# The token mixer of the last layer written out tile by tile, its logits three tiles ahead, its weights made before the last attention's first tile, its bias row added by TensorE

**Trace summary.** How to read it: one execution, slowest core, us unless ns; L and a number is a source line. 1 busy time by engine, 2 the same in 40 slices (tenths; PEclk the granted TensorE clock), 3 DMA queues, 4 the chain that set the end, 5 groups by cost and what they waited for, 6 DMA issues and landing times.

```text
span 1002.7 us, 16781 instructions
## 1 busy us (share of the span) xinstructions
PE 914.2 (91%) x5671; PEld 738.7 (74%) x5671; DVE 778.2 (78%) x1608; ACT 598.7 (60%) x1111; POOL 223.0 (22%) x192
## 2 busy tenths in 40 slices
PE   5999999989988888878999999999999999976798
PEld 5998777769976555556668878777689999832467
DVE  3897899858977886854558999999748999698751
ACT  5785688858746444332126888888686877524230
POOL 3001356100012575634000222220000000036600
PEclk9999999999999997878999999999989999989989
DMA  9930323100000000010002122210000000130001
GB/s 194 213 55 2 111 105 105 42 1 2 2 1 1 1 1 1 1 43 1 1 1 69 64 68 101 82 47 8 1 2 1 2 1 2 40 125 0 1 1 42
DMA packets 29409, 38.53 MB, mean 38 GB/s; under 512 B 4672, under 2 KB 25808, under 8 KB 27280
## 3 DMA queue, kind: packets, MB, share of 16 engines
q1 hardware_dynamic: 21024, 29.28, 9.1%
q0 software_dynamic: 8320, 8.39, 5.1%
HBM read 44.87 MB, written 1.18 MB: 46 GB/s over the span
## 4 chain that ended last, share of the span: by engine, by line
PE 62%; DVE 21%; issue 9%; ACT 3%; POOL 2%; DMA 2%; DVEq 0%; ACTq 0%; SPq 0%; POOLq 0%
PE ps L448 22%; PE ps L702 14%; DVE h_parts L861 5%; PE ps L1420 4%; PE ps L318 4%; DVE big L871 4%; DMA adjT<-in_adjT 2%; PE ps L1664 1%; PE ps L422 1%; PE ps L326 1%; DVE stats L272 1%; DVE big L1270 1%; PE ps L381 1%; PE ps L1006 1%; PE ps L1062 1%
## 5 line engine op out<-in xcount | busy, mean ns | idle before, releaser
L448 PE MATMUL ps<-G,big 128*128 128x129 f32 x2048 | 234.5, 275 | 2.2 <-DVE big L574 2.0
L448 PEld LDWEIGHTS ps<-G,big 128*128 128x128 f32 x2048 | 231.1, 192 | 3.4 <-DVE big L574 3.4
L574 DVE SCALAR_TENSOR_TENSOR big<-big,F,adjT 128x512 f32<-128x512 f32 x256 | 184.0, 746 | 30.6 <-PE ps L448 7.6
L702 PE MATMUL ps<-h_parts,w_parts 128*128 128x512 f32 x576 | 163.4, 393 | 7.2 <-DVE h_parts L861 7.1
L510 ACT ACTIVATE big<-ps,KF 128x512 f32<-128x512 f32 x256 | 157.9, 702 | 18.9 <-DVE big L574 14.5
L702 PE MATMUL ps<-hT_parts,w_parts 128*128 128x512 f32 x576 | 163.5, 394 | 0.5 <-PE ps L745 0.5
L871 DVE TENSOR_TENSOR big<-big 128x512 f32<-128x512 f32 x192 | 141.7, 741 | 10.1 <-ACT big L790 7.9
L861 DVE TENSOR_TENSOR h_parts<-big,h_parts 128x512 fp32r<-128x512 f32 x192 | 144.5, 754 | 1.1
L783 ACT CAST h_parts<-big 128x512 fp32r<-128x512 f32 x192 | 118.5, 617 | 36.8 <-DVE big L871 36.6
L790 ACT ACTIVATE big<-ps,b_T 128x512 f32<-128x512 f32 x192 | 130.9, 686 | 15.9 <-PE ps L702 14.9
L702 PEld LDWEIGHTS ps<-h_parts,w_parts 128*128 128x128 f32 x576 | 106.6, 188 | 37.7 <-issue 8.5
(11 more groups left out here) (300 smaller groups left out, 1173.2 us busy)
## 6 DMA issues: line engine op xcount, KB each, us to landing
big<-comb_L SPq DMA_DIRECT2D x14, 1024.0 KB, 4.9
adjT<-in_adjT POOLq DMA_DIRECT2D x8, 1024.0 KB, 32.1
expert_in<-in_L_ffn_W SPq DMA_DIRECT2D x16, 256.0 KB, 5.0
adjT<-in_L_hyinT SPq DMA_DIRECT2D x1, 2336.0 KB, 10.0
expert_in<-in_L_ffn_W SPq DMA_DIRECT2D x16, 128.0 KB, 4.7
x<-in_x SPq DMA_DIRECT2D x4, 256.0 KB, 4.7
adjT<-in_L_hyoutT SPq DMA_DIRECT2D x1, 1024.0 KB, 5.6
out<-x SPq DMA_DIRECT2D x4, 256.0 KB, 2.3
```

The lines of the kernel that those rows point to most:

```text
L448: mm = pe.matmul(ps[:, b0 + i // 2, i % 2 * VC:(i % 2 + 1) * VC], PR[:, j % SLOTS, i * P:(i + 1) * P], G[:, sign, j, :], start=(j == 0 and ...
L574: dve.scalar_tensor_tensor(PR[:, j % SLOTS, :], scaled[:, j % AHEAD, :], F[:, sign, j:j + 1], adjT[:, j, c * 512:(c + 1) * 512], ALU.min i ...
L702: mm = pe.matmul(out, w[p], xs[q], start=flags["first"] and step == 0, stop=flags["first"] and step == 2, skip_group_check=not flags["first"])
```

**Starting point.**

- time, median of 3 runs: 1008.01 us (1005.77 to 1009.27)
- time of the profiled execution: 1004.51 us, span 1002.7 us
- busy in the span: PE, DVE, ACT, POOL: 914.2, 778.2, 598.7, 223.0 us
- attention matmul L448: x2048 in 256 tiles, 234.5 us busy
- attention weighing L574 on DVE: x256, 746 ns each
- from 905 to 943 us: PE, DVE, ACT, POOL busy: 24.57, 30.23, 14.89, 26.47 us; clock 1.00
- from 867 to 887 us: PE, DVE, ACT, POOL busy: 17.44, 13.99, 7.82, 0.33 us; clock 0.83
- reciprocal in the mixer loop, L1792: x16, 203 ns each
- bias row added in the mixer loop, L1772: x16, 688 ns each

**Task.**

```python
def _L3_gnn_ref(inp, adj, W, a, wtrans):
    h = inp @ W
    Wh1 = h @ a[:out_features]
    Wh2 = h @ a[out_features:]
    e = jax.nn.leaky_relu(Wh1 + Wh2.T, negative_slope=ALPHA)
    mask = adj > 0
    attention = jax.nn.softmax(jnp.where(mask, e, NEG_INF), axis=1)
    negative_attention = -jax.nn.softmax(jnp.where(mask, -e, NEG_INF), axis=1)
    h_prime_double = jnp.concatenate([attention @ inp, negative_attention @ inp], axis=1)
    return jax.nn.elu(h_prime_double @ wtrans)

def _L3_ffn_ref(x, ...):
    H, P, G, NS, K = (8, 64, 64, 64, 3)
    fx = (x @ W_fx.T + b_fx).reshape(B, N, H, P).transpose(0, 2, 1, 3)
    xm = (x @ W_x.T + b_x).reshape(B, N, H, P).transpose(0, 2, 1, 3)
    temp = jnp.maximum(temperature, 1e-06)
    sw = jax.nn.softmax((xm @ W_slice.T + b_slice) / temp, axis=-1)
    snorm = sw.sum(2)
    st = jnp.einsum('bhnc,bhng->bhgc', fx, sw) / (snorm + 1e-05)[..., None]
    st = st.transpose(0, 2, 1, 3).reshape(B, G, D_INNER)
    ot = _hydra(st, ...)                      # a small state space mixer over the 64 slices
    ot = ot.reshape(B, G, H, P).transpose(0, 2, 1, 3)
    out = jnp.einsum('bhgc,bhng->bhnc', ot, sw).transpose(0, 2, 1, 3).reshape(B, N, D_INNER)
    return out @ out_w.T + out_b

# before these: three layers more (graph attention, mixture of experts, attention, Mamba-2, SAGE, experts)
x = x + _L3_gnn_ref(_layernorm(x, axis=-1), adj, ...)
x = x + _L3_ffn_ref(_layernorm(x, axis=-1)[None], ...)[0]
```

**Patch.** The loop over groups is written out for all 16 tiles, and the staged copies of `hT` and of the normalized rows go. The logits are made three tiles ahead, in four PSUM banks instead of two. The bias row is split into three bfloat16 parts (rows 0, 32 and 64 of `c_parts`, zeros elsewhere) and added by a second matmul with ones, so that VectorE takes maximum and difference from PSUM. `s_exp` and `s_sw` get three buffers instead of two. The weights are made ahead of the last attention's first tile, in place of 12 warming matmuls, and VectorE finishes them behind tiles 4, 7 and 10 of its first segment. The first three logits are issued right behind the last attention matmul, and the update, normalization and transposition of the last four tiles of rows are worked into the first tiles of the mixer; the square root there is taken by GpSimd. Three memsets go from VectorE to GpSimd. The diff, cut (removed blocks of the mixer's old loop are left out, since the old functions are shown above; add_rows, add_negative and exponential only move to an outer level and take L as an argument):

```diff
-        logit_w = in_adj(SI)
-        logit_c = in_adj(SI)
+        logit_w = expert_in[:, 1168:1168 + SI]
+        logit_c = top[:, :, :, :].rearrange("p r i e -> p (r i e)")[:, 0:SI]
...
-        o5 = 5 * N
+        o5 = 5 * N + 1024
         s_logit = big[:, o5:o5 + 1024].rearrange("p (b n) -> p b n", b=2)
-        s_exp = big[:, o5 + 1024:o5 + 2048].rearrange("p (b n) -> p b n", b=2)
-        s_sw = big[:, o5 + 2048:o5 + 3072].rearrange("p (b n) -> p b n", b=2)
-        s_acc = big[:, o5 + 3072:o5 + 3584]
-        s_hT = big[:, o5 + 3584:o5 + 4096].rearrange("p (i n) -> p i n", n=P)
-        s_h = big[:, o5 + 4096:o5 + 4608].rearrange("p (i d) -> p i d", d=D)
+        s_exp = big[:, o5 + 1024:o5 + 2560].rearrange("p (b n) -> p b n", b=3)
+        s_sw = big[:, o5 + 2560:o5 + 4096].rearrange("p (b n) -> p b n", b=3)
+        s_acc = big[:, o5 + 4096:o5 + 4608]
         h_all = big[:, 4 * N:5 * N].rearrange("p (i d) -> p i d", d=D)
         hz, hy_b, hy_mix = (Gf[0:SG, N + q * SI:N + (q + 1) * SI] for q in range(3))
-        hy_tdA, hy_dec = s_logit[0:SG], s_exp[0:SG]
+        hy_tdA, hy_dec = s_logit[0:SG], s_exp[0:SG, 0:2]
...
+        ones_bf = sb("ones_bf", [P, P], BF16)
+        c_rest = sb("c_rest", [P, SI])
+        c_parts = sb("c_parts", [P, SI], BF16)
...
+        def rooted_by_pool(n, c):
+
+            return n == 4 or n == 7 and c == NG - 1
...
-            if n != 4:
+            if not rooted_by_pool(n, c):
                 dve.wait_ge(S("std"), NG * n + c + 1)
                 dve.reciprocal(rstd[:, tiles], std[:, tiles]).then_inc(S("rstd"), 1)
...
-            warm(pe, 0, 12)
+            if L == "L3":
+                slice_weights_tensor(pe)
+            else:
+                warm(pe, 0, 12)
...
+            if L == "L3":
+                return
             if L == "L0":
                 gates(pe, 0, n + 1, NG - 2, 4 + NG % 2)
                 pe.wait_ge(S("gate_sums"), NG - 2)
-            warm(pe, 4 + (NG - 1) % 2, 40 if L == "L3" else 30)
+            warm(pe, 4 + (NG - 1) % 2, 30)
...
-            if L != "L3":
-                norm_turned(act, n + 1, NG - 2, 4 + (NG - 2) % 2)
+            if L == "L3":
+                return
+            norm_turned(act, n + 1, NG - 2, 4 + (NG - 2) % 2)
             if L == "L0":
                 hT_high(act, n + 1, NG - 2)
-            exponential(NG - 1)
+            exponential(act, L, NG - 1)
             norm_std(act, n + 1, NG - 1)
             norm_scalar(act, n + 1, NG - 1)
...
+                    if L == "L3" and k == SEG0[L] and j in (4, 7, 10):
+                        slice_weights_vector(dve, (j - 4) // 3)
...
             attend(*segments[-1])
-            add_rows(NG - 1)
+            if L == "L3":
+                return
+            add_rows(dve, L, NG - 1)
             if L == "L0":
                 gate_sums(dve, 0, NG - 2, 4 + NG % 2)
-            add_negative(NG - 1)
+            add_negative(dve, L, NG - 1)
...
+        LOGITS = [0, 1, 6, 7]
...
-        def slice_weights_tensor(pe, before_x):
+        def slice_weights_tensor(pe):
 
             pe.wait_ge(S("logits_loaded"), later("logits_loaded", 16 * 5))
-            pe.wait_ge(S("zeros"), 1)
-            pe.wait_ge(S("x_updates"), before_x)
             for h in range(SH):
-                pe.matmul(ps[:, 0, h * SG:(h + 1) * SG], wx_h[:, h, :], ws_T, start=True, stop=True)
+                pe.matmul(ps[:, 4, h * SG:(h + 1) * SG], wx_h[:, h, :], ws_T, start=True, stop=True)
             for h in range(SH):
-                mm = pe.matmul(ps[:, 1, h * SG:(h + 1) * SG], bx_T[:, h:h + 1].to_broadcast([NS, P]), ws_T,
+                mm = pe.matmul(ps[:, 5, h * SG:(h + 1) * SG], bx_T[:, h:h + 1].to_broadcast([NS, P]), ws_T,
                                start=True, stop=True)
             mm.then_inc(S("s_weights"), 1)
-            for w in range(0, SI, 256):
-                mm = pe.matmul(ps[:, 2, w:w + 256], zeros[:, 0:P], zeros[:, 0:256], start=(w == 0), stop=False,
-                               skip_group_check=True)
-            mm.then_inc(S("s_cleared"), 1)
...
         def slice_tensor(pe, n):
             pe.wait_ge(S("s_logit_w"), 2)
...
+            pe.wait_ge(S("s_c_parts"), 5)
+
+            def logits(i):
+                if i % 4 == 0:
+                    hT_ready(pe, n, i // 4)
+                on_tile(pe, "s_sub", i - 4)
+                pe.matmul(ps[:, LOGITS[i % 4], :], hT[:, i * P:(i + 1) * P], logit_w, start=True, stop=False)
+                pe.matmul(ps[:, LOGITS[i % 4], :], ones_bf[:, :], c_parts[:, :], start=False, stop=True)\
                     .then_inc(S("s_logits"), 1)
 
...
+            pe.wait_ge(S("att_pos"), NG)
+            for i in range(3):
+                logits(i)
+            hT_ready(pe, n, NG - 2)
+            for w in range(0, SI, 256):
+                pe.matmul(ps[:, 4, w:w + 256], zeros[:, 0:P], zeros[:, 0:256], start=(w == 0), stop=False,
+                          skip_group_check=True)
+            pe.wait_ge(S("att_neg"), NG)
+            warm(pe, 2, 26)
+            for i in range(NT):
+                if i == 5:
+                    norm_tensor(pe, n, NG - 1, 5)
+                if i + 3 < NT:
+                    logits(i + 3)
+                on_tile(pe, "s_sw", i)
+                pe.matmul(ps[:, 4, :], h_all[:, i, :], s_sw[:, i % 3, :], start=False, stop=False,
+                          skip_group_check=True).then_inc(S("s_A"), 1)
+                on_tile(pe, "s_swT", i - 2)
+                for k in range(4):
+                    mm = pe.transpose(ps[:, 2 + i % 2, k * P:(k + 1) * P], s_sw[:, i % 3, k * P:(k + 1) * P],
+                                      ident[:, :])
+                mm.then_inc(S("s_turned"), 1)
+            pe.wait_ge(S("s_acc"), NT - 1)
+            pe.wait_ge(S("s_zeroed"), 1)
             pe.matmul(ps[:, 5, :], ones[:, :], s_acc, start=True, stop=True).then_inc(S("s_norm"), 1)
...
         def slice_scalar(act, n):
...
+            def exps(i):
+                on_tile(act, "s_sub", i)
+                on_tile(act, "s_sw", i - 3)
+                act.activation(s_exp[:, i % 3, :], s_logit[:, i % 2, :], ACT.Exp).then_inc(S("s_exped"), 1)
+
+            exps(0)
+            exponential(act, "L3", NG - 1)
+            for i in range(NT):
+                if i + 1 < NT:
+                    exps(i + 1)
+                on_tile(act, "s_turned", i)
+                if i == 4:
+                    act.wait_ge(S("x_updates"), need["slice"])
+                act.copy(sw_T[:, :, i * P:(i + 1) * P],
+                         ps[:, 2 + i % 2, :].rearrange("p (k n) -> p k n", k=4)).then_inc(S("s_swT"), 1)
+                if i == 3:
+                    norm_scalar(act, n, NG - 1)
+                if i == 6:
+                    norm_turned(act, n, NG - 1, 5)
...
         def slice_pool(pool, n):
...
+            pool.wait_ge(S("weights_used"), NT * (SEG0["L3"] + 2 * NG))
+            pool.memset(block_o[:, :, :], 0.0).then_inc(S("y_block"), 1)
+            pool.memset(hc_raw[:, :, :], 0.0).then_inc(S("y_clear"), 1)
+            pool.memset(hy_mix, 0.0).then_inc(S("y_clear"), 1)
+            for i in range(NT):
+                if i == 3:
+                    norm_pool(pool, n, NG - 1)
+                on_tile(pool, "s_rec", i)
+                on_tile(pool, "s_turned", i - 3)
+                if i >= 3:
+                    pool.wait_ge(S("s_acc"), max(1, i - 3))
+                pool.tensor_tensor(by_head(s_sw[:, i % 3, :]), by_head(s_exp[:, i % 3, :]),
+                                   heads8(s_rec[:, i % 2, :], P, SG), ALU.mult).then_inc(S("s_sw"), 1)
+                if i:
+                    on_tile(pool, "s_sw", i)
+                    if i > 1:
+                        pool.wait_ge(S("s_acc"), i - 1)
+                    pool.tensor_tensor(s_acc, s_sw[:, 0, :] if i == 1 else s_acc, s_sw[:, i % 3, :], ALU.add)\
+                        .then_inc(S("s_acc"), 1)
...
+        def slice_weights_vector(dve, step):
+            if step == 0:
+                dve.wait_ge(S("logits_loaded"), later("logits_loaded", 16 * 5))
+                dve.tensor_scalar(temp_b, temp_b, 1e-6, None, ALU.max).then_inc(S("s_temp"), 1)
+                dve.memset(ones_bf[:, :], 1.0).then_inc(S("s_c_parts"), 1)
+                dve.memset(c_parts[:, :], 0.0).then_inc(S("s_c_parts"), 1)
+                dve.memset(ones[:, :], 1.0).then_inc(S("s_zeroed"), 1)
+                dve.wait_ge(S("s_temp"), later("s_temp", 1))
+                dve.reciprocal(temp_b, temp_b).then_inc(S("s_temp"), 1)
+            if step == 1:
+                dve.wait_ge(S("s_weights"), later("s_weights", 1))
+                dve.wait_ge(S("s_temp"), later("s_temp", 2))
+                dve.tensor_tensor(by_head(logit_w), by_head(ps[:, 4, :]), heads8(temp_b, P, SG), ALU.mult)\
+                    .then_inc(S("s_logit_w"), 1)
+                dve.tensor_tensor(by_head(logit_c), by_head(ps[:, 5, :]), bs_b.unsqueeze(1).to_broadcast([P, SH, SG]),
```

(138 more changed lines are left out.)

43 lines of the change are left out of this document (4 added, 39 removed).

**After the run.** The edit saved 1.6% of the run time.

The changed kernel takes 991.58 us (median of 4 runs, 985.63 to 993.61) against 1006.89 us (4 runs, 1005.27 to 1009.27) of the kernel before: a ratio of 0.984, 95% interval 0.980 to 0.988. The profiled execution took 991.59 us, its span is 989.8 us, against 1004.51 and 1002.7 us.

What follows compares the result with a forecast made beforehand. Before, VectorE limits the mixer's loop at 3.49 us per tile; after, VectorE (2.75), GpSimd (2.6) and TensorE (about 2.4) come together. Terms -17 - 9 + 3.3 + 2.5 = -20 us give 988 us, range 981 to 996.

Steps and rivals of the forecast that it cites:

- The direction: Whole kernel: faster, chance 0.95; within 0.3%, 0.02; slower, 0.03.
- the loop: Mixer's tiles: without the addition and loop ends VectorE needs 2.75 us per tile; 15 tiles take 41 instead of 50, minus 9.
- the early start: Between attention and mixer: weights leave the serial part, first logits use ready rows; first mixer weights 874.3 instead of 891.5, minus 17 us.
- the weights: Before the last attention's first tile: 32 small matmuls replace 12 warming ones, plus some 5 us of VectorE work; plus 2.5 us.
- the normalization in it: Inside the mixer's loop: normalizing the last four tiles adds about 3.3 us of VectorE.
- The half clock in the loop: Mixer's loop: TensorE waits often, clock halves, 4.8 us per tile, 77 for 16, about 1014 us; slower given 0.03.

**Why the time was right and four of its terms were not.**

The forecast was 988 us, and 991.58 us was measured, inside its range of 981 to 996. The direction holds, and so does what was said of the loop, that VectorE is relieved there. The sizes do not. Against its terms the early start came out 3.1 us worse and the weights 6.7 us worse, the loop 4.9 us better, and the part behind the loop, for which no term stood, 2.8 us better. That these nearly cancel is luck. The weight lay elsewhere too: the forecast had 17 us in the early start and 9 in the loop, while the parts put back one by one show nearly all of the gain in the loop: 15.7 us for the bias row, 2.8 for the last rows' work, none for the weights.

**The main cause is the row added by TensorE.** With only the bias row put back to VectorE, and every other part of the change kept, the kernel took 1007.2 us, the time of the kernel before (ratio 1.000, 0.997 to 1.003). That part alone is worth 15.7 us of the 18.0 by which the changed stretch shrank (260.2 against 244.5 us with the row by TensorE, 262.5 before). This holds among the other parts of the change; what the row by TensorE would bring to the kernel before by itself was not tried. It takes two things from VectorE in each of the 16 tiles: the addition, 0.68 us, and what GpSimd did to the subtraction. How the 15.7 us divide between the two was not tried. Where the subtraction had both inputs in SBUF it took 1.09 us on the mean in the kernel before and 1.36 us in the written-out loop with the row by VectorE; where it read PSUM it took 0.691 us in all 16 tiles. The kernel before shows the meeting (L1778 is the subtraction, L1740 GpSimd's running sum):

```profile
884.92 0.69 DVE L1778 TENSOR_TENSOR big<-big,s_max 128x512 f32<-128x512 f32 x1
891.72 1.26 POOL L1740 TENSOR_TENSOR big<-big 128x512 f32<-128x512 f32 x1
891.93 1.60 DVE L1778 TENSOR_TENSOR big<-big,s_max 128x512 f32<-128x512 f32 x1
903.47 0.69 DVE L1778 TENSOR_TENSOR big<-big,s_max 128x512 f32<-128x512 f32 x1
903.48 1.80 POOL L1740 TENSOR_TENSOR big<-big 128x512 f32<-128x512 f32 x1 [0.16 <-POOL big L1736]
```

With GpSimd idle the subtraction took 0.69 us; begun just behind GpSimd's sum it took 1.60 and ended 0.55 us after the sum; begun just ahead of it, it took 0.69, and it was the sum that took 1.80 instead of 1.27. The Trainium skill, "SBUF — State Buffer", section "Who interferes with whom", says that a VectorE instruction with two SBUF inputs contends with a GpSimd instruction that reads SBUF, while one with at most one SBUF input, outside VectorE's two-port modes, does not. These traces agree, 1.60 and 1.66 against 0.69 us.

**The loop: forecast minus 9, and plus 3.3 for the normalization in it; measured minus 10.6** (54.0 to 43.4 us from first to last scaling). Of the 4.9 us between the two, 4.0 lie in the kernel before: the forecast gave its 15 tiles 50 us, since it put the first scaling too late (see the early start), and they took 54.0, 3.60 each. For the changed loop it had 41 us and the 3.3, which is 44.3, and 43.4 was measured, but by two errors that nearly cancel. The tile was priced too high, at 2.75 us with VectorE as the limit: the subtraction was taken over at 1.09 us from the kernel before, although the change moves its input to PSUM. It had to be asked what made 1.09 of an instruction whose neighbours of the same shape take 0.69. With the normalization kept out of the loop, a tile takes 2.52 us on the mean, and GpSimd sets it (1.04 + 1.27 and the gaps). The normalization was priced too low: with it inside, the loop took 5.6 us more (43.4 against 37.8), not 3.3, part of it the half clock told of below. VectorE waited 1.70 us there for the square root by GpSimd, and small VectorE operations beside GpSimd took longer than in the kernel before, where GpSimd was idle at that point (L305 1.00 against 0.16 us, L309 1.54 against 0.60 for two):

```profile
896.75 1.00 DVE L305 SCALAR_TENSOR_TENSOR shift<-mean_var,rstd 128x4 f32<-128x4 f32 x1 [1.70 <-POOL rstd L287]
897.67 1.54 DVE L309 TENSOR_SCALAR big<-x,mean_var,rstd 128x128 f32<-128x128 f32 x2
```

**The half clock in the loop**, by which the forecast saw 1014 us, came only once. In the changed kernel the granted clock was 0.63 from 902 to 904 us and 0.52 from 904 to 906, behind 2.12 us in which TensorE waited for GpSimd, and the two scalings around it stood 3.9 us apart. In the kernel with 12 warming matmuls behind the weights the clock held 1.00 there, the same two scalings stood 2.5 us apart, and the whole loop took 41.7 instead of 43.4 us.

**The early start: forecast minus 17 (24.6 to 7.4 us from the attention's end to the first scaling); measured minus 13.9** (19.7 to 5.8 us). The chain's step at 887.03 us in the kernel before was read as the mixer's first work on VectorE, and from it the first scaling was put at 891.5 us and 16 tiles at 55.8 us. It was the third tile's addition; the mixer's loop begins at 881.43 us (L1772 is the addition, L1736 GpSimd's scaling):

```profile
881.43 0.69 DVE L1772 TENSOR_TENSOR big<-ps,adjT 128x512 f32<-128x512 f32 x1 [0.16 <-PE ps L1574]
886.67 1.04 POOL L1736 TENSOR_TENSOR big<-big,s_rec 128x512 f32<-128x512 f32 x1 [211.93 <-DVE s_rec L1792]
887.03 0.69 DVE L1772 TENSOR_TENSOR big<-ps,adjT 128x512 f32<-128x512 f32 x1 [0.59 <-PE ps L1574]
```

The chain ran over TensorE's warming matmuls and the third logits instead. A chain shows what ended last, and a line that appears there for the first time has not necessarily run for the first time. Nor is an early start a gain by itself: with the last rows finished ahead of the mixer, the first scaling came 8.4 us later and the kernel took 994.18 us, 2.8 us more by its trace, since the loop gave 5.6 us back.

**The weights ahead of the attention: forecast plus 2.5; measured plus 9.2** (126.8 to 136.0 us). The sum priced 32 small matmuls at full clock in place of 12 warming ones, about 2.4 us more, beside some 2.5 us for which VectorE has no room, and entered 2.5 in all. In the kernel before the clock fell too as this stretch began (0.55 from 740 to 742 us), but with the 12 warming matmuls it was back at 1.00 from 744 us. In the changed kernel it stayed at 0.50 through 7.0 us of small matmuls and some 5 us of attention. So the first attention matmul came some 5 us later behind the first spread of the row sums, the first 16 took 3.81 instead of 1.95 us, and VectorE's third piece left TensorE idle for 1.6 us. Warming matmuls ahead of the small ones did not help: the clock rose to 0.97 and was back at 0.50 behind them, 135.8 us. It fell there, from 744 to 750 us, while the profile shows TensorE busy for 2.00 us of every 2, so no pause that the profile shows explains it; what in the small matmuls does was not tried. Nor did it help to spread them over eight attention tiles, where the clock held 1.00, but a tile took 0.78 us more, 134.8 us. The Trainium skill, "TensorE: Matmul & The Clock Gate", section "What's actually happening", has two levels, 1.2 and 2.4 GHz, set by how busy the engine has been lately. The levels agree with these traces; a fall at full busy share does not fit that rule, if busy is what the profile counts as busy. The kernel before gave a hint of it: behind the same 32 matmuls, its first 4 logit matmuls took 3.78 us, and later ones 0.87 for 2.

**What moving the weights was worth: nothing that these runs can show.** With the weights back behind the attention, and all else of the change kept, the stretch took 243.9 us against 244.5, and the kernel 991.04 us. What was saved behind the attention had been paid in front of it.

**Behind the loop: no term was forecast; measured minus 2.8** (62.1 to 59.3 us). Most of it lies with TensorE: the 48 matmuls of 64 columns for the slices' projection take 4.86 us, against 7.34 in the kernel before, where the granted clock was 0.50 from 957 to 961 us. All seven changed variants show 59.2 or 59.3 us; why the clock holds there in them was not tried.

**Ahead of the change** the two profiled executions differ by 5.1 us in code that did not change. The eight traces spread there over 10.8 us (740.2 to 751.0), so this is read as scatter between executions and not as an effect of the change; a small effect on that part is not excluded. By the traces' record of the clock, it was at half there for 55 us in the kernel before, 65 in the changed one and 75 in the trace with the latest cut, so the clock is a likely source of the scatter, though not of all of it. The sum closes: 9.2 + 5.1 - 13.9 - 10.6 - 2.8 = -13.0, the spans' 12.9.

**What to carry to other kernels.**

Before an operation's duration is carried over into a forecast, compare it with others of its shape: a surplus can belong to what runs beside it; here it went when one operand moved to PSUM. Price small matmuls that stand in a run of their own by what follows them as well, since here they left the clock at half for the large ones. And read the start of a pipeline from the timeline of its first tile, not from the chain, and a gain of start only from where the loop ends.

**What was not expected of the hardware.**

- TensorE's granted clock fell from 0.97 to 0.50 within 32 float32 matmuls of 64 rows and 64 columns, with no idle time of TensorE in the stretch by the profile.
- Four such matmuls between attention matmuls at full clock made a tile 0.78 us longer, where four in a run of them take 0.48: 0.3 us more than their own time. What in the mixing costs that was not tried.
- A VectorE subtraction of two SBUF operands beside GpSimd took up to 1.67 us instead of 0.69, and in the written-out loop with the row by VectorE the two met in 11 of 16 tiles: 1.36 us on the mean, a tile 3.85 us, against 1.09 and 3.60 in the loop of four tiles to a turn. Where the subtraction began first, GpSimd's sum took 1.80 us instead of 1.27.
